# An attention and soft-MoE layer on eight cores: constants ahead in the DMA queue, denominators inverted on ScalarE, transposes of the first norm a slot ahead

## The diff under test

The constants `ones_bf` and `mask` are loaded ahead of x, and `b_out` gets a semaphore of its own that only the product with the gate waits for. PE makes the modulation columns before it waits for constants. ACT reads the row sums from PSUM with Ln, then Exp of the negative gives the reciprocal, in place of Identity on ACT and `reciprocal` on DVE. DVE, not ACT, scales and shifts the first norm's transposed tiles out of PSUM. These transposes, the statistics and the loads of x run one slot further ahead. In a slot, DVE masks the second scores and makes phi of q before `attended` of the first; ACT's list is reordered.

```diff
...
                 def _(e):
                     e.dma_start(c_fm[:], dr["c_fm"][:]).then_inc(c_in, 16)
                     for dst, src in ((ident_bf, "ident_bf"), (gx_col, "gx_col"),
-                                     (gs_col, "gs_col")):
+                                     (gs_col, "gs_col"), (ones_bf, "ones_bf"), (mask, "mask")):
                         e.dma_start(dst[:], dr[src][:]).then_inc(const_in, 16)
 
                     def load_ln(i):
...
 
                     load_ln(0)
                     load_ln(1)
-                    for dst, src in ((ones_bf, "ones_bf"), (mask, "mask")):
-                        e.dma_start(dst[:], dr[src][:]).then_inc(const_in, 16)
-                    e.dma_start(b_out_row[0:1, :], dr["b_out"][:]).then_inc(const_in, 16)
-                    for i in range(2, 8):
+                    e.dma_start(b_out_row[0:1, :], dr["b_out"][:]).then_inc(bout_in, 16)
+                    for i in range(2, 9):
                         load_ln(i)
                     for s in range(SLOTS):
                         t = op_tile(s + 1)
...
                             e.wait_ge(x2_ok, t + 1)
                             e.dma_start(dr["x2_sp"][t * 128:(t + 1) * 128, :], x2_b[t % 3][:]
                                         ).then_inc(x2_st[t % 3], 16)
-                        if s + 8 < NT:
-                            load_ln(s + 8)
+                        if s + 9 < NT:
+                            load_ln(s + 9)
                     e.wait_ge(x2_st[0], 16 * 6)
                     e.wait_ge(x2_st[1], 16 * 5)
                     e.wait_ge(x2_st[2], 16 * 5)
...
                                     ).then_inc(wqk_in[p], 16)
                     e.dma_start(w_out[:], dr["w_out"][:]).then_inc(wout_in, 16)
                     e.wait_ge(half_ok, 1)
-                    for i in range(6):
+                    for i in range(7):
                         normalize(i)
                     for s in range(SLOTS):
                         if s == 1:
...
                             load_mod(3)
                         if op_tile(s - 2) is not None:
                             row_norm(op_tile(s - 2))
-                        if s + 6 < NT:
-                            normalize(s + 6)
+                        if s + 7 < NT:
+                            normalize(s + 7)
                         if op_tile(s - 1) is not None:
                             second_rstd(op_tile(s - 1))
 
...
 
                     def xn_transpose(i, s):
                         e.wait_ge(xn_ok, i + 1)
-                        e.wait_ge(lt_ev, min(s + 5, NT))
+                        e.wait_ge(lt_ev, min(s + 6, NT))
                         if i >= 1:
                             e.wait_ge(xt_ev, i)
                         for j in range(DJ):
...
                         tr.then_inc(xt_mm, 1)
 
                     e.wait_ge(silu_ok, 1)
-                    e.wait_ge(const_in, 16 * 6)
                     mod_cols()
+                    e.wait_ge(const_in, 16 * 5)
                     for i in range(4):
                         ln_transpose(i, None)
                     e.wait_ge(wv_in, 16)
...
                         values(t)
                     e.wait_ge(proj_in, 16)
                     fold_proj(0)
+                    ln_transpose(4, None)
                     for s in range(SLOTS):
                         u = s - 1
                         if s in REP and REP[s] == 2:
...
                             scores(u, 1)
                         if s < UNITS:
                             keys(s)
-                        if s + 4 < NT:
-                            ln_transpose(s + 4, s)
+                        if s + 5 < NT:
+                            ln_transpose(s + 5, s)
                         if 0 <= u < UNITS:
                             weighted(u, 1)
                         if s + 4 < 17:
...
                         e.drain()
                         e.bn_aggr(mv1[:, 2 * i:2 * i + 2], st1[:, o:o + 12]).then_inc(bn_ok, 1)
 
+                    def ev_ln(i):
+                        e.wait_ge(lt_mm, i + 1)
+                        for j in range(DJ):
+                            c = j * HS + 3 + i * 128
+                            ev = e.tensor_scalar(hx[:, c:c + 128], t_bf[:, j * 128:(j + 1) * 128],
+                                                 oneca_col[:, j:j + 1], sa_col[:, j:j + 1],
+                                                 ALU.mult, ALU.add)
+                        ev.then_inc(lt_ev, 1)
+
                     def masked(u, hh):
                         n = 2 * u + hh
                         nq = group_span(u // 4)[1]
...
                         h = 2 * (u % 4) + hh
                         e.wait_ge(za_mm, n + 1)
                         e.wait_ge(zs_cp, n + 1)
-                        e.reciprocal(z_sb[n % 2][:, 0:nq], z_sb[n % 2][:, 0:nq])
-                        e.drain()
                         o = tok % CAT
                         cut = min(nq, CAT - o)
                         for a, b, at in ((0, cut, o), (cut, nq, 0)):
...
                                                        ALU.max, ALU.add).then_inc(rep_ev, 1)
                         e.drain()
                         if m == 0:
+                            e.wait_ge(bout_in, 16)
                             e.tensor_tensor(gab_bf[:], ga_rep[0:1, :], b_out_row[0:1, :], ALU.mult
                                             ).then_inc(gab_ok, 1)
 
...
                         e.memset(hx[:, j * HS + 3 + N:(j + 1) * HS], 0.0)
                     e.memset(tiny[:], 1e-8)
                     e.memset(mhalf[:], -0.5).then_inc(half_ok, 1)
-                    e.wait_ge(const_in, 16 * 6)
+                    e.wait_ge(const_in, 16 * 5)
                     e.tensor_tensor(gprod_col[:], gx_col[:], gs_col[:], ALU.mult)
                     for i in range(4):
                         stats(i)
                     e.wait_ge(mv_mm, 1)
                     e.tensor_copy(sa_col[:], b_s[:, 0:8])
-                    e.tensor_scalar(oneca_col[:], b_s[:, 8:16], 1.0, None, ALU.add
-                                    ).then_inc(mod_ok, 1)
-                    stats(4)
-                    stats(5)
+                    e.tensor_scalar(oneca_col[:], b_s[:, 8:16], 1.0, None, ALU.add)
+                    e.drain()
+                    for i in range(4):
+                        ev_ln(i)
+                    for i in range(4, 7):
+                        stats(i)
+                    ev_ln(4)
                     for s in range(SLOTS):
                         u = s - 1
                         if s in REP and REP[s] == 2:
...
                         if op_tile(s - 1) is not None:
                             add_x(op_tile(s - 1))
                         if 0 <= u < UNITS:
-                            attended(u, 0)
                             masked(u, 1)
                         if s < UNITS:
                             phi_q(s)
                         if 0 <= u < UNITS:
-                            attended(u, 1)
+                            attended(u, 0)
+                        if s + 5 < NT:
+                            ev_ln(s + 5)
                         if s < UNITS:
                             phi_k(s)
-                        if s + 6 < NT:
-                            stats(s + 6)
+                        if 0 <= u < UNITS:
+                            attended(u, 1)
+                        if s + 7 < NT:
+                            stats(s + 7)
                         if op_tile(s - 1) is not None:
                             second_norm(op_tile(s - 1))
                         if s in REP and REP[s] != 2:
...
 
                 @blk.scalar
                 def _(e):
-                    def ev_ln(i):
-                        e.wait_ge(lt_mm, i + 1)
-                        for j in range(DJ):
-                            c = j * HS + 3 + i * 128
-                            ev = e.activation(hx[:, c:c + 128], t_bf[:, j * 128:(j + 1) * 128],
-                                              AF.Identity, bias=sa_col[:, j:j + 1],
-                                              scale=oneca_col[:, j:j + 1])
-                        ev.then_inc(lt_ev, 1)
-
                     def ev_values(t):
                         for half in range(2):
                             e.wait_ge(v_mm, 2 * t + half + 1)
...
                         e.wait_ge(zs_mm, n + 1)
                         if n >= 2:
                             e.wait_ge(at_ok, n - 1)
-                        e.activation(z_sb[n % 2][:, 0:nq], b_z[:, 0:nq], AF.Identity,
-                                     bias=tiny[:, 0:1]).then_inc(zs_cp, 1)
+                        e.activation(z_sb[n % 2][:, 0:nq], b_z[:, 0:nq], AF.Ln,
+                                     bias=tiny[:, 0:1])
+                        e.drain()
+                        e.activation(z_sb[n % 2][:, 0:nq], z_sb[n % 2][:, 0:nq], AF.Exp,
+                                     scale=-1.0).then_inc(zs_cp, 1)
```

(30 more changed lines are left out.)

## The program it belongs to

```python
# x: (8, 2048, 1024); per core one batch entry
mod = (silu(c) @ wmod).reshape(8, 6, 1, -1)
sa, ca, ga, sb, cb, gb = (mod[:, i] for i in range(6))
ga = (2 * (ga >= 0) - 1) * maximum(abs(ga), 0.25)      # gb likewise
h = layernorm(x) * (1 + ca) + sa
x = x + ga * attn(h)
h = layernorm(x) * (1 + cb) + sb
x = x + gb * soft_moe(h)

def attn(x):                       # 8 heads of 128, 64 features, window of 7
    q, k, v = split(x @ w_qkv, 3)
    q_phi = elu(q @ proj) + 1.0
    k_phi = elu(k @ proj) + 1.0
    s = einsum('bhnf,bhnwf->bhnw', q_phi, k_phi[window of 7 around n])
    z = 1.0 / (s.sum(-1) + 1e-08)
    out = einsum('bhnw,bhnwd->bhnd', s, v[the same window]) * z
    return out @ w_out + b_out
```

## The kernel as it stood

| what | value |
|---|---|
| time, median of 3 | 2203.83 us |
| the profiled execution's own time, span of its slowest core | 2212.49 us, 2210.8 us |
| PE, DVE, ACT, POOL busy | 1914.9, 809.3, 609.1, 149.8 us |
| `reciprocal` on DVE (L578) | 40, 108.5 us in all, mean 2713 ns |
| eviction of the first norm's transposes on ACT (L705), 0 to 640 us | 128, 46.5 us in all |
| clock granted to PE, slices of 55.3 us from 0 to 608 | 0.9 0.9 0.8 0.8 0.8 0.7 0.7 0.6 0.8 0.8 0.6 |

### Profiler output for the unedited kernel

The page is one execution under the profiler, slowest core; times in us unless marked ns, Lnnn a source line. Parts: engine busy times, 40 slices in busy tenths (PEclk is TensorE's granted clock), DMA queues, the critical chain, the costliest instruction groups (busy, mean ns, idle before and its releaser), DMA issues.

```text
span 2210.8 us, 25058 instructions; the slowest of 8 cores (2203.5 to 2210.8 us)
## 1 busy us (share of the span) xinstructions
PE 1914.9 (87%) x9504; PEld 885.2 (40%) x9504; DVE 809.3 (37%) x878; ACT 609.1 (28%) x944; POOL 149.8 (7%) x268
## 2 busy tenths in 40 slices
PE   0176667766289999999999999999999999999998
PEld 0133223333134444444444444444444444444443
DVE  0126665577165655565101000000000001048994
ACT  0154244344254443443120202020202020312221
POOL 0211011012111101100000000000000000000000
PEclk9988877688689999999999999999999999999999
DMA  9625410112656899643410010101010101429762
GB/s 162 135 62 105 95 58 27 47 62 86 133 168 169 193 207 189 181 156 120 153 66 34 1 39 1 38 1 39 1 39 1 39 1 56 140 89 286 229 194 72
DMA packets 64309, 213.84 MB, mean 97 GB/s; under 512 B 5057, under 2 KB 34113, under 8 KB 53058
## 3 DMA queue, kind: packets, MB, share of 16 engines
q1 hardware_dynamic: 53458, 145.12, 19.7%
q0 software_dynamic: 10736, 67.13, 16.2%
HBM read 194.42 MB, written 76.55 MB: 123 GB/s over the span
## 4 chain that ended last, share of the span: by engine, by line
PE 68%; issue 2%; DVE 1%; DMA 1%; ACT 0%; SPq 0%; DVEq 0%; POOL 0%; POOLq 0%; ACTq 0%
PE bank L1080 20%; PE bank L1101 20%; PE bank L1061 10%; PE bank L1038 9%; PE bank L1138 8%; PE bank L1050 1%; DMA xn_tm<-L_sp 1%; DVE m_run L1253 1%; SPq L963 0%; DVE reg_a L1217 0%; ACT reg_h L1339 0%; PE bank L1119 0%; DVE m_run L1202 0%; DVEq L1207 0%; PE bank L1148 0%
## 5 line engine op out<-in xcount | busy, mean ns | idle before, releaser
L1370 ACT ACTIVATE reg_h<-bank 128x512 bf16<-128x512 f32 x256 | 152.7, 597 | 706.5 <-PE bank L1080 706.5
L1238 DVE TENSOR_TENSOR reg_e<-bank,gb_rep 128x512 bf16<-128x512 f32 x56 | 36.1, 686 | 690.3 <-PE bank L1101 690.3
L1038 PE MATMUL bank<-hx,reg_h 128*128 128x512 bf16 x1024 | 231.1, 385 | 40.5 <-ACT reg_h L1339 24.1
L1101 PE MATMUL bank<-reg_a,reg_h 128*128 128x512 bf16 x1024 | 226.2, 379 | 0.0
L1101 PE MATMUL bank<-xn_tm,reg_h 128*128 128x512 bf16 x1024 | 226.2, 379 | 0.0
L1061 PE MATMUL bank<-reg_a,xn_tm 128*128 128x512 bf16 x1024 | 225.7, 379 | 0.5 <-DVE reg_s L1227 0.5
L1080 PE MATMUL bank<-reg_s,reg_f 128*128 128x512 bf16 x1024 | 222.6, 379 | 0.6 <-DVE reg_s L1227 0.6
L1080 PE MATMUL bank<-reg_s,hx 128*128 128x512 bf16 x1024 | 222.5, 379 | 0.0
L1038 PEld LDWEIGHTS bank<-hx,reg_h 128*128 128x128 bf16 x1024 | 101.1, 99 | 164.4 <-issue 47.8
L1080 PEld LDWEIGHTS bank<-reg_s,reg_f 128*128 128x128 bf16 x1024 | 100.3, 98 | 120.9 <-issue 0.7
L1101 PEld LDWEIGHTS bank<-xn_tm,reg_h 128*128 128x128 bf16 x1024 | 100.3, 98 | 120.8
(11 more groups left out here) (148 smaller groups left out, 1786.5 us busy)
## 6 DMA issues: line engine op xcount, KB each, us to landing
L_sp<-reg_h SPq DMA_DIRECT2D x32, 1024.0 KB, 5.1
xn_tm<-L_sp SPq DMA_DIRECT2D x20, 1024.0 KB, 14.2
rm_rep<-slot_embeds SPq DMA_DIRECT2D x32, 512.0 KB, 6.6
w_bf<-w POOLq DMA_DIRECT2D x12, 1024.0 KB, 12.2
x_ln<-x SPq DMA_DIRECT2D x16, 512.0 KB, 3.5
xn_tm<-wmod POOLq DMA_DIRECT2D x4, 2048.0 KB, 16.2
x_b<-x SPq DMA_DIRECT2D x16, 512.0 KB, 3.7
x_sp<-x_b SPq DMA_DIRECT2D x16, 512.0 KB, 2.8
```

Source lines behind the costliest of these rows:

```text
L1038: mm = e.matmul(bank[nb][:, 0:512], se_g[(i // 4) % 2][:, c:c + 128], hx[:, j * HS + nb * 512:j * HS + (nb + 1) * 512], start=(j == 0), st ...
L1101: mm = e.matmul(bank[4 + 2 * (t % 2) + half][:, 0:512], reg_h[:, hc * 512 + st * 128:hc * 512 + (st + 1) * 128], w2_at(hc, half), start=(h ...
L1370: e.activation(reg_h[:, hc * 512:(hc + 1) * 512], bank[u % 4][:, 0:512], AF.Gelu).then_inc(h_act, 1)
```

## Forecast, written ahead of the run

PE was taken to set the pace of a slot in the attention block, the first 570 us, but to wait often. Gains of 48.7 + 35 + 5 = 89 us off 2204 gave about 2115 us, range 2075 to 2165.

## On the chip

Faster: a run takes 5.0% less time than it did.

The kernel after takes 2102.2 us (2102.21 and 2102.30) where the kernel before takes 2203.83: ratio 0.9499, interval 0.9337 to 0.9662. (The ratio takes in another execution of the kernel before, of 2231.45 us; the two times named give 0.954.) It is faster, by about 101 us.

A forecast was written before the change was run, and what follows sets the result against it.

The forecast's parts named there:

- 48.7 + 35 + 5 = 89 us: Attention block: `values` wait for the evicted tile, half the masked-scores wait, and faster evictions at the head, summed as gain.
- the 48.7 us should nearly all go: PE's wait in `values` for the normalized tile ACT evicts, from 100 to 570 us, nearly all removed by transposes a slot ahead.
- Half of the wait of 70.2 us for masked scores: PE's wait for DVE's masked scores, 100 to 570 us: about 35 us goes; the rest, for scores just made, stays.
- ACT's second pass charged at nothing: Slots: ACT pays a second pass per denominator, sheds a 2.9 us eviction per tile, stays under PE's load; no charge.
- The head: Before the slots: constants free DVE and PE from a wait ending at 61.6 us; only four faster evictions count, about 5 us.
- GpSimd's first power: At the head: its start at 86.70 us, after a 23.02 us gap laid to no engine, was expected to stand.
- A higher clock: A clock that rises with fewer gaps could give more than the sum; no size given.
- The rival: Each of 40 denominators reloads activation tables twice at 1.28 us, 103 us exposed: about 2218 us; no separate chance given.
- The second norm's chain: Chain over DVE, GpSimd and ACT could become the slot's limit and give less gain; no size given.

## Afterwards

### Why the prediction came out right, and where its sum did not

2115 us was forecast, with 2075 to 2165 around it; 2102.2 us was measured. **The main cause:** taking the reciprocals off DVE and moving the transposes a slot ahead, together. These two alone, put into the old kernel, took it from about 2214.8 to 2114.6 us on one chip, nearly the whole gain, with PE idle for 87.8 us in the slots instead of 141.1 and a granted clock of 0.91 instead of 0.78; new order, eviction on DVE and constants ahead leave about 12 us by the end of the attention block (472.0 against 460.1 us), and no run parts it in full; with the order of DVE's list alone put back the kernel took 2122 to 2124 us.

The direction and the place were right, and the sum of 48.7 + 35 + 5 = 89 us was near the 101 measured, but in part by luck. Of the 84 us of waits in it, PE's idle time in the slots gave back 63 (141.1 to 77.8 us); faster matmuls, which it left out, gave about 41. The steps:

- *"With the transposes a slot ahead, the 48.7 us should nearly all go."* They went, but not by that part alone. With the transposes ahead and the reciprocals still on DVE, the kernel gained only 11 us (2196 against 2207): 33.8 us of wait came up behind phi of k, the feature map of the keys, which DVE makes behind a 3.2 us reciprocal and which in the slot of the kernel before that was looked at ended 0.85 us after the eviction. With the reciprocals gone and the transposes where they were, the gain was 27 us, and the wait for the evicted tile grew from 48.7 to 62.3. The step that failed is taking that wait as a term of its own: the first half of `values` needs the tile, the second half the bank that phi of k frees, and as long as PE stood for the tile, the wait for the bank could not show. As the change has both parts, the term came out right.
- *Half of the wait of 70.2 us for masked scores, about 35, should go.* More of it went: 22.6 us are left, all at the first of a slot's two heads, and the second mask no longer holds PE. But the same matmul now waits 23.1 us for `attended` (DVE's scaling of the first head's sums, which frees its bank), so that by 45.7 against 70.2 only 24.5 were saved.
- *ACT's second pass charged at nothing, since ACT stays under PE's load.* That step failed: a pass can be waited for on an engine that is seldom busy. `attended` waited 29.4 us for it in the slots, and those 23.1 us stand behind `attended`. It is still the better choice: with the reciprocal back on DVE in place of Ln and Exp the same wait was 64.1 us, and the kernel took 2164 us.
- *The head (the start, before the slots), about 5 us from faster evictions.* 3.3 us measured; GpSimd's first power (a column raised to -0.5) did not move (86.70 to 86.81 us), as said.
- *A higher clock "could give more".* It was left out of the sum and was the largest term mis-sized: PE was busy 300.9 us in the slots before and 256.7 after, 44 us less (some 3 of them missing records), as the granted clock rose from 0.78 to 0.90. In the kernel before, after 4.66 us of waiting, the first eight 512-column matmuls of `values` came 0.43 us apart at a granted clock of 0.50 (the 1.2 GHz level); in the kernel after, without the wait, eight took 1.89 us, 0.236 each, at 1.00. The Trainium skill ("TensorE: Matmul & The Clock Gate", part 1 on the clock gate) says that a throttled clock is the default and activity releases it; these rows agree.
- *The rival: Ln and Exp in two activation tables, loaded in turn, 2218 us.* It did not happen: Ln and Exp ran 40 times each in the slots after a single load of 1.28 us there. The Trainium skill ("ScalarE: Activation LUTs", section on table sets) lists one set that holds both; the trace agrees.
- Not foreseen: shorter slots overtake a 2 MB load of modulation weights, and PE waits 9.3 us for it once. The second norm's chain, feared as the next limit, did not become one: PE waited 12.3 us for it in the slots, and 13.8 before.

The second block neither gained nor lost: it took 1641.1 us before, and 1640.9 in the kernel after without the slot ahead.

### What to carry to other kernels

A wait at one instruction can cover the wait of a later one on the same engine, and the profile then shows the first alone. Before counting a wait as a gain, look up in the timeline when the next things that the engine needs come free, and take away together what ends close together. A test of one part alone can call a good part worthless: 11 and 27 us alone were 100 together. Where PE waits a few microseconds in each slot, count the clock as a term of its own, from matmuls of the same shape after a wait and without one.

### What the runs showed of the hardware

- GpSimd's first power after nine queued weight loads started at 86.70 us before and at 86.81 after, though what it reads was ready at 63.7 us in one and 56.1 in the other: the gap was not of a fixed length (23.02 and 30.70 us). The last of those loads landed 80.3 us after its issue at 5.92 us, at about 86.2. In the six other kernels it landed at 87.2 to 88.8 us, and in all eight the power started 0.5 us behind it. That the power waits for this load is likely by that, but was not tried.
- A reciprocal of 488 columns on DVE took 3.20 us; Ln and Exp of the same on ACT took 0.65 and 0.61.
- Eight evictions of 128x128 bf16 out of PSUM with two column operands took 2.11 us on DVE and 2.90 on ACT.
